# First attention with 64-row score products and a bf16 mask product, weight steps spread over five pairs, and expert weights scaled and turned in later slots

**Profiler page.** The page is one execution under the profiler, slowest core; times in us unless marked ns, Lnnn a source line. Parts: engine busy times, 40 slices in busy tenths (PEclk is TensorE's granted clock), DMA queues, the critical chain, the costliest instruction groups (busy, mean ns, idle before and its releaser), DMA issues. The chain is left out here.

```text
span 455.0 us, 7551 instructions
## 1 busy us (share of the span) xinstructions
PE 376.5 (83%) x2562; PEld 308.8 (68%) x2562; DVE 335.4 (74%) x878; ACT 260.8 (57%) x776; POOL 155.2 (34%) x120
## 2 busy tenths in 40 slices
PE   1988888988899977559978599687959979979996
PEld 1666666766678864338767488576748758868985
DVE  8498889788953377997887763656479988885553
ACT  1577888888896646365657154856435426326331
POOL 1135454445443013666665683412220220310000
PEclk9999999999999998697989799989769989989999
DMA  6611010101100200000000012032011100000001
GB/s 183 187 31 41 19 34 31 43 19 27 39 13 1 60 24 0 0 0 1 0 1 1 0 42 82 1 91 71 1 41 42 40 1 1 2 0 1 1 0 48
DMA packets 20869, 13.93 MB, mean 31 GB/s; under 512 B 2392, under 2 KB 19936, under 8 KB 20832
## 3 DMA queue, kind: packets, MB, share of 16 engines
q1 hardware_dynamic: 16016, 10.25, 7.6%
q10 hardware_dynamic: 4816, 3.21, 2.4%
HBM read 12.92 MB, written 0.52 MB: 30 GB/s over the span
## 5 line engine op out<-in xcount | busy, mean ns | idle before, releaser
L351 POOL TENSOR_TENSOR px<-px,rec 128x1024 f32<-128x1024 f32 (+1 forms) x32 | 49.0, 1531 | 75.8 <-DVE rec L832 75.8
L704 ACT ACTIVATE oT<-ps,weight_stat 128x512 f32<-128x512 f32 x56 | 38.3, 686 | 60.5 <-PE ps L1591 60.3
L1200 DVE SCALAR_TENSOR_TENSOR oT<-ps,weight_stat,oT 128x512 f32<-128x512 f32 x56 | 41.7, 749 | 26.4 <-ACT oT L704 20.8
L462 ACT ACTIVATE px<-px,negm 128x129 f32<-128x129 f32 (+1 forms) x128 | 56.6, 448 | 4.7 <-DVE negm L827 4.7
L1284 PE MATMUL ps<-kT,qT 128*128 128x256 f32 (+1 forms) x256 | 47.1, 327 | 0.0
L382 POOL TENSOR_TENSOR px<-px,rec 128x1024 f32<-128x1024 f32 (+1 forms) x16 | 30.5, 1904 | 36.8 <-DVE rec L1028 36.8
L1284 PEld LDWEIGHTS ps<-kT,qT 128*128 128x128 f32 x256 | 38.7, 191 | 2.5
L1318 PE MATMUL ps<-pt,v_sb 128*64 128x128 f32 x384 | 28.0, 280 | 12.6 <-ACT oT L476 9.8
L819 DVE CUSTOM_DVE_ANT_0 px<-ps,bias 128x128 f32<-128x128 f32 (+1 forms) x128 | 37.9, 351 | 0.0
L1318 PEld LDWEIGHTS ps<-pt,v_sb 128*64 128x64 f32 x384 | 20.6, 136 | 23.8 <-issue 15.8
L1461 PE MATMUL ps<-kT,qrT 128*128 128x128 f32 (+1 forms) x128 | 30.0, 357 | 0.3 <-ACT kT L606 0.3
(11 more groups left out here) (242 smaller groups left out, 982.0 us busy)
## 6 DMA issues: line engine op xcount, KB each, us to landing
wraw<-in_L_ffn_w SPq DMA_DIRECT2D x12, 192.0 KB, 2.6
bias<-in_fside_16xSxS ACTq DMA_DIRECT2D x7, 256.0 KB, 2.6
bias<-in_fside_16xSxS ACTq DMA_DIRECT2D x7, 128.0 KB, 2.1
k_rot<-in_L_ffn_w SPq DMA_DIRECT2D x2, 448.0 KB, 3.4
kv_sb<-in_L_ffn_w SPq DMA_DIRECT2D x2, 448.0 KB, 3.6
kv_sb<-in_L_ffn_w SPq DMA_DIRECT2D x4, 192.0 KB, 3.4
x_sb<-in_x SPq DMA_DIRECT2D x2, 256.0 KB, 2.9
wq_full<-in_L_cond_Wq SPq DMA_DIRECT2D x1, 512.0 KB, 4.5
```

The costliest lines, as they stand in the source:

```text
L351: pool.tensor_tensor(px[u][:, :, 0:W], px[u][:, :, 0:W], rec[u][:].unsqueeze(2).to_broadcast([P, 4, W]), ALU.mult).then_inc(s_norm, 1)
L462: ins = act.activation(px[u][:, k, 0:W + 1], px[u][:, k, 0:W + 1], ACT.Exp, bias=negm[u][:, k:k + 1], scale=-1.0, accum_out=sums[u][:, k:k ...
L704: act.activation(gate[n % NBUF], ps[:, 2 * (n % 2), :], ACT.Silu, scale=st[n // (2 * FG) % 2][:, 2, s:s + 1]).then_inc(ev("gate_ready"), 1)
L1200: dve.scalar_tensor_tensor(out=up[n % NBUF], in0=ps[:, 2 * (n % 2) + 1, :], scalar=st[n // (2 * FG) % 2][:, 2, FG + s:FG + s + 1], in1=gat ...
```

**Old kernel.**

- median of 3 runs: 455.95 us (455.91 to 456.78)
- the profiled execution's own time: 456.73 us
- its span in the profile: 455.0 us
- mean granted TensorE clock: 0.942 of full speed
- PE busy: 376.5 us (83%), 2562 instructions
- PEld busy: 308.8 us (68%)
- DVE busy: 335.4 us (74%), 878 instructions
- ACT busy: 260.8 us (57%), 776 instructions
- POOL busy: 155.2 us (34%), 120 instructions

**Computes.**

```python
# first attention: B 4, N 256, D 128, H 16, DH 64
sim = einsum('bhid,bjd->bhij', q, k) + concat([null_col, attn_bias])
sim = where(causal_mask, neg, sim)
sim = where(mask_p[:, None, None, :], sim, neg)
out = einsum('bhij,bjd->bhid', softmax(sim), v)
out = layernorm(out.reshape(b, n, INNER) @ Wo, g_out)

def qgroup(w):                        # every weight of the second layer
    scales = clip(wmax - wmin, 1e-05) / 15
    base = clip(round(-wmin / scales), 0, 15)
    return (clip(round(w / scales) + base, 0, 15) - base) * scales

# experts
for e in range(8):
    up = silu(hn @ qgroup(w1[e]).T) * (hn @ qgroup(w3[e]).T)
    moe = moe + rw[:, e:e + 1] * (up @ qgroup(w2[e]).T)
return x + h + moe
```

**Modification.** Keys and queries are kept once, with 64 rows for each head, and a head's score product runs over its 64 rows only. A bf16 product of a row of ones with a mask row (one row per head filled, the others zero) opens each score sum; the heads alternate inside. The query copy is one instruction of 128 partitions instead of two of 64. The bank copy of unit 2 goes from ScalarE to VectorE. The weight chain is done in three parts (8, 4 and 8 groups) with two steps per unit, over the first four and a half pairs, instead of seven parts with three steps per unit; the scalings on ScalarE move from the last pair to the last three. In the experts GpSimd scales group 1 ahead of the split of the second half, and w2 ahead of w1 and w3; VectorE rounds one or two slots later; from the second group on the turns come two slots later.

```diff
-        kz = [kT[:, h, :] for h in range(2)]
+        keys = kT[:, 0, :]
+        masked = sb("masked", [P, NT], BF16)
+        first_row = sb("first_row", [P, P], BF16)
...
-        qT = [sb(f"qT{h}", [P, NT]) for h in range(2)]
+        qT = sb("qT", [P, NT])
...
+            pool.memset(masked[:], 0.0).then_inc(ev("mask_zeroed"), 1)
+            pool.memset(first_row[:], 1.0).then_inc(ev("mask_zeroed"), 1)
...
             pool.tensor_tensor(hx, y_sb[:], x_sb[:], ALU.add).then_inc(ev("hx_ready"), 1)
+            scale2(1)
+            scale13(1)
             split("hn_ready", 1, "hn_split")
-            for n in range(1, E // 2):
+            for n in range(2, E // 2):
+                scale2(n)
                 scale13(n)
-                scale2(n)
...
-                for h in range(2):
-                    r = slice(DH * h, DH * h + DH)
-                    ins = act.activation(qT[h][r, half * HALF:(half + 1) * HALF], ps[r, 7, :], ACT.Copy)
-                ins.then_inc(s_qev, 1)
+                act.activation(qT[:, half * HALF:(half + 1) * HALF], ps[:, 7, :], ACT.Copy).then_inc(s_qev, 1)
...
-                act.wait_ge(ev("w_chain"), (PAIRS_A - 1) * W_STEPS)
-                n = (GB - HB) // 4
-                for g in range(HB + n * u, HB + n * u + n):
-                    act.activation(wraw[:, g, :], wraw[:, g, :], ACT.Copy, scale=q_stat[:, 2, g:g + 1]).then_inc(ev("w_dequantised"), 1)
+                act.wait_ge(ev("w_chain"), 3 * W_STEPS)
+                g = HB + (hp - 5) * 4 + u
+                act.activation(wraw[:, g, :], wraw[:, g, :], ACT.Copy, scale=q_stat[:, 2, g:g + 1]).then_inc(ev("w_dequantised"), 1)
...
-                if u != 3:
+                if u < 2:
                     turned_copy(hp, u)
...
-            for h in range(2):
-                dve.memset(kz[h], 0.0).then_inc(s_zero, 1)
-            for h in range(2):
-                dve.memset(qT[h][DH * (1 - h):DH * (2 - h), :], 1.0).then_inc(ev("query_ones"), 1)
...
-                    after(turned_copy_d, hp, u, 3)
-                    if not last:
-                        weight_step(hp, 3 * u)
+                    after(turned_copy, hp, u, 3)
+                    weight_step(hp * 8 + 2 * u)
                     add(hp, u)
-                    if not last:
-                        weight_step(hp, 3 * u + 1)
                     after(invert, hp, u, 1)
                     rowmax(hp, u)
                     if u == 0 and hp == 0:
                         values()
-                    if not last:
-                        weight_step(hp, 3 * u + 2)
+                    weight_step(hp * 8 + 2 * u + 1)
...
-                if hp == 0:
-                    at, n, dst = slice(0, HB), HB, wint[:]
-                else:
-                    at, n = bass.ts(hp + (HB // 2 - 1), 2), 2
-                    dst = wraw[:, at, :]
+                kind, i = count // W_STEPS, count % W_STEPS
+                if kind > 2:
+                    return
+                first_group, n = ((0, HB), (HB, 2 * KVH), (HB + 2 * KVH, HB))[kind]
+                at = slice(first_group, first_group + n)
+                dst = wraw[:, at, :] if kind else wint[:]
...
-                late = 3 if q == 0 else 0
+                late = 3 if q == 0 else 2
...
-                        if i == 3:
+                        if i == (5 if q == 0 else 4):
                             low13(q + 1)
-                        if i == 4:
+                        if i == (6 if q == 0 else 5):
                             ints13(q + 1)
...
                 for hd in range(2):
-                    for b2 in range(2):
+                    r = slice(hd * DH, (hd + 1) * DH)
+                    pe.matmul(ps[:, 2 * k + hd, 0:2 * W].rearrange("p (b c) -> p b c", b=2), first_row[r, :],
+                              masked[r, :].rearrange("p (b c) -> p b c", b=B)[:, 2 * bh:2 * bh + 2, 0:W],
+                              start=True, stop=False, skip_group_check=True)
+                for b2 in range(2):
+                    for hd in range(2):
+                        r = slice(hd * DH, (hd + 1) * DH)
                         b = 2 * bh + b2
                         t = 2 * b + i
-                        dst = ps[:, 2 * k + hd, b2 * W:(b2 + 1) * W]
-                        ins = pe.matmul(dst, qT[hd][:, t * P:(t + 1) * P], kz[hd][:, b * N:b * N + W], start=True, stop=True)
+                        ins = pe.matmul(ps[:, 2 * k + hd, b2 * W:(b2 + 1) * W], qT[r, t * P:(t + 1) * P], keys[r, b * N:b * N + W],
+                                        start=False, stop=(b2 == 1), skip_group_check=True)
```

More of the change, by code:

```diff
@@ L176, in build @@
         s_rec, s_norm, s_turn = sem("sum_inverted"), sem("probs_normalised"), sem("probs_turned")
-        s_pta, s_ptd, s_pv, s_oev = sem("turned_copied_act"), sem("turned_copied_dve"), sem("values_mixed"), sem("mix_copied")
+        s_pta, s_ptd, s_pv, s_oev = sem("turned_bank_4_copied"), sem("turned_bank_5_copied"), sem("values_mixed"), sem("mix_copied")
         s_wod, s_ln2 = sem("wo_done"), sem("ln2_chain")
         s_out = sem("out_written")
-        s_zero = sem("key_rows_zeroed")
         block = ctx.enter_context(nc.Block())
@@ L495, in load_bias, with dequantise_b @@
                 act.dma_start(bias_sb[i][:], src).then_inc(s_bias1 if i else s_bias0, 16)
-            def dequantise_b(u):
-                act.wait_ge(ev("w_chain"), (PAIRS_A - 1) * W_STEPS)
-                n = (GB - HB) // 4
-                for g in range(HB + n * u, HB + n * u + n):
-                    act.activation(wraw[:, g, :], wraw[:, g, :], ACT.Copy, scale=q_stat[:, 2, g:g + 1]).then_inc(ev("w_dequantised"), 1)
+            def dequantise_b(hp, u):
+                act.wait_ge(ev("w_chain"), 3 * W_STEPS)
+                g = HB + (hp - 5) * 4 + u
+                act.activation(wraw[:, g, :], wraw[:, g, :], ACT.Copy, scale=q_stat[:, 2, g:g + 1]).then_inc(ev("w_dequantised"), 1)
             def pair(hp, last=False):
@@ L510, in pair @@
                     after(exps, hp, u, 1)
-                    if last:
-                        dequantise_b(u)
+                    if 5 <= hp < 5 + (GB - HB) // 4:
+                        dequantise_b(hp, u)
                     if u == 0 and hp:
@@ L529, in _ @@
             act.wait_ge(s_pe0, 10)
-            act.wait_ge(s_zero, 2)
-            for h in range(2):
-                r = slice(DH * h, DH * h + DH)
-                act.activation(kz[h][r, :], ps[r, 2:4, :].rearrange("p b c -> p (b c)"), ACT.Copy,
-                               scale=float(DH) ** -0.5).then_inc(s_act0, 1)
+            act.activation(keys, ps[:, 2:4, :].rearrange("p b c -> p (b c)"), ACT.Copy, scale=float(DH) ** -0.5).then_inc(s_act0, 1)
             q_copy(0, 1)
@@ L784, in _ @@
             dve.wait_ge(s_mask, 16)
-            dve.wait_ge(s_zero, 2)
+            dve.wait_ge(ev("mask_zeroed"), 2)
             for h in range(2):
-                r = slice(DH * (1 - h), DH * (1 - h) + 1)
-                m0(dve.tensor_scalar(kz[h][r, :], mask_u[r].rearrange("p b n -> p (b n)"), -1.0, -MASKED, ALU.add, ALU.mult))
+                r = slice(DH * h, DH * h + 1)
+                m0(dve.tensor_scalar(masked[r, :], mask_u[r].rearrange("p b n -> p (b n)"), -1.0, -MASKED, ALU.add, ALU.mult))
             dve.wait_ge(s_pe0, 11)
@@ L838, in turned_copy @@
                 o = 4 if u < 2 else 0
[L839 to L843, removed]
+                bank, copied = (4, s_pta) if u == 2 else (5, s_ptd)
+                dve.tensor_copy(pt[u % 2][:, o:o + 4, :], ps[:, bank, :].rearrange("p (k c) -> p k c", k=4)).then_inc(copied, 1)
             def pair(hp, last=False):
                 for u in range(4):
-                    after(turned_copy_d, hp, u, 3)
-                    if not last:
-                        weight_step(hp, 3 * u)
+                    after(turned_copy, hp, u, 3)
+                    weight_step(hp * 8 + 2 * u)
                     add(hp, u)
-                    if not last:
-                        weight_step(hp, 3 * u + 1)
                     after(invert, hp, u, 1)
@@ L870, in levels, with weight_step @@
                 return dve.tensor_scalar(st(5), st(4), -MAGIC, QMAX, ALU.add, ALU.add)
-            def weight_step(hp, i):
-                if hp == 0:
-                    at, n, dst = slice(0, HB), HB, wint[:]
-                else:
-                    at, n = bass.ts(hp + (HB // 2 - 1), 2), 2
-                    dst = wraw[:, at, :]
+            def weight_step(count):
+                kind, i = count // W_STEPS, count % W_STEPS
[4 more added lines that the diff above has]
+                dst = wraw[:, at, :] if kind else wint[:]
                 w = wraw[:, at, :]
@@ L887, in wide @@
                     return row.unsqueeze(2).to_broadcast([P, n, D])
-                if i:
-                    dve.wait_ge(ev("w_chain"), hp * W_STEPS + i)
-                elif hp == 0:
+                if count:
+                    dve.wait_ge(ev("w_chain"), count)
```

(9 more changed lines are left out.)

**Outcome.** Faster: a run takes 3.8% less time than it did.

The changed kernel takes 439.61 us (median of 4 runs, 438.15 to 440.21) where the kernel before takes 456.03 us: 16.4 us less. The ratio on record is 0.9618, 95% interval 0.9593 to 0.9642, and stands for 17.4 us; from here on a gain given with a ratio goes by the ratio. Its profiled span is 436.4 us at a mean granted clock of 0.953.

A forecast was written before the change was run, and what follows sets the result against it. TensorE was taken to pace the first attention narrowly, busy 16.30 of 18 us. From 455.95 us, 10 came off in the first attention and 7 in the experts, giving 439 us, 8 times in 10 between 428 and 450.

The forecast's parts named there:

- two heads share the array: First attention's score products: on 64 rows each, issued alternately, two heads run at once; full sharing would save 22.6 us.
- the net saving on TensorE: First attention: shorter score products save 8 us, less 4 to 6 us for mask products; counted as 6 us net.
- the weight loads: First attention, TensorE: 37.3 us busy, not halved in number, hiding less well; they hold the score products' saving to 8 us.
- The mask products: First attention, TensorE: new products estimated from 256-column rows at 237 ns a record, adding 4 to 6 us.
- waits for ScalarE: First attention: of the 9.8 us that value products wait for ScalarE, 4 us were expected back.
- a lighter weight chain is harmless: First attention: VectorE loses more than half its weight steps but takes one bank copy per pair; no separate time given.
- 10 us forecast for the first attention: First attention's stage total: 6 us net on TensorE and 4 us of waits for ScalarE.
- 7 of the 12.7 us: Experts: TensorE's 6.4 and 6.3 us waits; earlier scaling and later rounding and turning should return 7 us.
- The rival: First attention: half-row heads do not share the array, 32 mask products add about 10 us; 461 us, slower given 0.08.

**Why the total was right and its parts were not.**

The main cause of the gain is in the experts: 13.6 of 456 us come from the expert part alone (ratio 0.9702). TensorE no longer stands there for 4.76, 3.35 and 2.96 us, the first time because VectorE, which it waited for, itself stood 6.05 us for weights of the next group that GpSimd had not yet scaled, the other times because VectorE's rounded weights were not yet there to be turned; and the clock no longer falls behind those waits. The score products on 64 rows, alone, give 7.8 us (0.9829), and the rearranged weight chain, alone, takes 3.4 us back (1.0075). The three sum to 18.0 us; the change measured 17.4 by its ratio of 0.9618.

**Right: two heads share the array.** The step was read from half-width value products that already ran at 73 ns a record. With both heads put on one half the kernel lost 3% (ratio 0.9910 instead of 0.9618) and a large unit's four products went from 1.03 back to 1.89 us.

**Mis-sized, twice and in opposite ways: the net saving on TensorE.** It was put at 6 us, with the weight loads, not halved in number, holding the products' saving to 8. The loads overlap by halves like the products: their busy time fell from 37.3 to 20.2 us, and the products' from 45.3 to 25.0. The mask products, put at 4 to 6 us, cost 10.2; the forecast speaks of 32 of them, and there are two in each of the 32 units, 64. The net is 10.1 us of busy time.

**Right in part: waits for ScalarE.** They were to give back 4 of 9.8 us and gave 5.0. But the fourth bank copy and the long weight steps went onto VectorE's list, and the value products' wait for VectorE rose from 2.1 to 9.7 us.

**Wrong: that a lighter weight chain is harmless.** It was forecast as relief. It has fewer steps, and more of them of 1024 elements, at 1.2 us and more; those that round stand in front of the bank copy and against GpSimd's normalisation (2.92 us beside one, 1.89 without), and TensorE waits 1.80 us behind them. The two pairs in which they end took 16.48 and 15.60 us, where the shorter scores with the old chain took 14.15; a pair behind the chain's end took 13.46. TensorE's granted clock was 0.91 from 22 to 58 us, as with the weight chain alone; it was full before and with the score products alone. So of 10 us forecast for the first attention about 4 came: 5.6 in the trace, 1.6 of them scatter at the start, and 3.8 by the ratios of the change (0.9618) and of the expert part alone (0.9702). That the chain costs is measured; how it costs is read from the trace.

**Under-sized: the experts.** The forecast took back 7 of the 12.7 us that TensorE waited for VectorE. It got 8.3 of them, and a term that the forecast does not have, the clock. From the first gate product to the last TensorE's idle time fell by 7.9 us in all (2.7 in group 0, 5.2 in the later groups), and its busy time by 5.1 us with the same products (33.26 to 31.20 and 85.32 to 82.27), as the granted clock rose from 0.84 to 0.95 and from 0.96 to 1.00. Filling the three waits with idle products, so that only the clock changed, gave 2.5 us; the busy time that the clock frees is thus only in part on the path.

**The rival fell.** It had 461 us, by heads that do not share the array: they share it. Its price was too high as well: with both heads put on one half, so that nothing is shared, the kernel took 451.6 us. The rival had the experts give 5 us, and they gave 13.6.

The total was right by luck: some 6 us too much in one stage and 6 too little in the other cancel.

**What to carry to other kernels.**

What a chain of small steps woven into a pipelined loop costs is decided by where its long steps fall and what stands behind them in their engine's list, not by its sum. A chain of about half the busy time on VectorE (26 us instead of 49) made this kernel 0.75% slower, and the old chain begun two positions later made the pair with its 1024-element steps 19.22 us long instead of 16.09 and the later pairs 13.90 instead of 14.15. A wait of the engine that sets the pace costs its own length and, where the clock falls behind it, more; so consume a helper engine's result some slots after it is due, which was worth 2.3% here by moving a few lines. And forecast stage by stage, and check stage by stage: a right total can hide two wrong terms.

**What the runs showed of the hardware that was not expected.**

Half-height products of two heads overlap even when they are not alternated: head by head the four products of a large unit took 1.13 us, alternating 1.03, on one half 1.89. A 2-element VectorE step took 1.35 us when a GpSimd normalisation was under way and 0.17 when none was. TensorE's clock stood at or near half (0.50 to 0.66 in the stretches read) behind waits of 2.96 to 4.76 us, in which it did nothing, and at full (1.00) when the same waits were filled with products.
